# The last eight gathers without the wait between their fours, and a new order of steps from the last tile to the final attention

## What was changed

GpSimd no longer waits ahead of the last group of four gathers. On all engines the steps from the last tile on are reordered: the turn and convolutions of the last tiles come before values and cross scores of layer 2, the third projection comes before the second shift, two cross steps change places and banks, the last normalisations of layer 2 move in part from VectorE to ScalarE, and in the last layer key bias, values and scores take a new order. Bank assignments and waits follow the new order.

```diff
 PACE = 4
+PACED = 32
...
 CROSS = ((0, EARLY, EARLY, MIDDLE), (EARLY, EARLY + 1, 0, MIDDLE), (EARLY + 1, MIDDLE, 0, MIDDLE),
-         (0, EARLY, MIDDLE, TILES), (EARLY, MIDDLE, MIDDLE, TILES), (MIDDLE, MIDDLE + 1, 0, TILES), (MIDDLE + 1, TILES, 0, TILES))
+         (0, EARLY, MIDDLE, TILES), (MIDDLE, MIDDLE + 1, 0, TILES), (EARLY, MIDDLE, MIDDLE, TILES), (MIDDLE + 1, TILES, 0, TILES))
...
         acc = table_rest[:, :, :].rearrange("p k c -> p (k c)")[:, 0:EARLY * (C + 1)].rearrange("p (t c) -> p t c", c=C + 1)
-        joined = spare[:, 3072:3072 + 2 * (C + 1)].rearrange("p (t c) -> p t c", c=C + 1)
-        acc_at = 3072 + 2 * (C + 1)
+        acc_at = 3072
         acc_middle = spare[:, acc_at:acc_at + MIDDLE * (C + 1)].rearrange("p (t c) -> p t c", c=C + 1)
...
         def w3_bank(g):
-            return (b1, a0, a0)[g]
+            return (b1, a0, a1)[g]
         def qk2_bank(g):
...
         def cross_bank(n):
-            return (pc, pd, pc, pd, a1, pc, pd)[n]
+            return (pc, pd, pc, pd, pc, a1, pd)[n]
         def tr2_bank(n):
...
         def v3_bank(h):
-            return (b0, d1)[h]
+            return (d0, d1)[h]
         def o3_bank(t):
...
                     at, issued = t * DMA_TAPS + k, sum(map(dma_taps, range(t))) + k
-                    if issued and issued % PACE == 0:
+                    if 0 < issued <= PACED and issued % PACE == 0:
                         if k:
...
                     pe.wait_ge(spread_ready, PRODUCTS)
-                if g == 2:
-                    pe.wait_ge(acc_ready, EARLY)
                 first, end = GROUPS1[g]
...
                 pe.wait_ge(k2_copied, projected)
-                pe.wait_ge(v2_ready, projected)
-                if n >= 5:
-                    pe.wait_ge(cross_max, (3, 4)[n - 5])
-                elif n in (2, 3):
+                if n in (0, 5):
+                    pe.wait_ge(v2_ready, projected)
+                if n in (2, 3, 4):
                     pe.wait_ge(cross_max, n - 1)
+                elif n == 6:
+                    pe.wait_ge(cross_max, 4)
                 width = (key_end - key) * P
...
                 elif e == 5:
-                    pe.wait_ge(x2_added, len(GROUPS1))
+                    pe.wait_ge(acc_ready, EARLY)
                 elif e == 6:
...
             def l2_values_middle(t):
                 if t == EARLY:
-                    pe.wait_ge(cross_max, 5)
+                    pe.wait_ge(cross_max, 6)
                     pe.wait_ge(exp2_done, 7)
...
             def l2_turn(n):
-                pe.wait_ge(o2_early, n + 1)
+                pe.wait_ge(o2_late, (4, 6, 7)[n])
                 if n == 0:
-                    pe.wait_ge(o2_late, 2)
                     pe.wait_ge(exp2_done, len(EXPS2))
+                if n == 2:
+                    pe.wait_ge(o2_early, 1)
                 first, end = ENDS[n]
...
             def l3_v(h):
...
                     pe.wait_ge(scaled3, 3)
+                    pe.wait_ge(t3_low_ready, 1)
                     pe.wait_ge(x3_ready, len(ENDS))
...
-            def l3_scores(t):
-                if t == 0:
+            def l3_scores(t, parts=(0, 1, 2)):
+                if t == 0 and 0 in parts:
                     pe.wait_ge(t3_rounded, 1)
...
                     pe.wait_ge(exp3_done, t - 1)
-                for part, (q, k) in enumerate(((t3_high, x3_high), (t3_high, x3_low), (t3_low, x3_high))):
+                for part in parts:
+                    q, k = ((t3_high, x3_high), (t3_high, x3_low), (t3_low, x3_high))[part]
                     if t == 0 and part == 1:
...
                                                 stop=part == 2)
-                last.then_inc(s3_mm, 1)
+                if 2 in parts:
+                    last.then_inc(s3_mm, 1)
             def l3_turn(t):
                 pe.wait_ge(exp3_done, t + 1)
-                if t == 0:
-                    pe.wait_ge(v3_ready, 1)
-                else:
+                if t:
                     pe.wait_ge(pt_act, t)
...
             l2_values_early(0)
             l2_values_early(1)
             l2_project(1)
+            l1_turn(7)
             l2_values_early(2)
-            l1_turn(7)
+            l1_conv2(2)
+            l2_cross(0)
+            l1_conv3(2)
+            l2_cross(1)
             l2_values_early(3)
-            l2_cross(0)
-            l1_conv2(2)
-            l2_cross(1)
-            l1_conv3(2)
             l2_cross(2)
-            keep_warm(a1, 2)
+            pe.wait_ge(acc_ready, EARLY)
+            keep_warm(a0, 2)
+            l2_project(2)
             l2_shift(1)
-            l2_project(2)
             l2_shifted(4)
             l2_shifted(5)
-            pe.wait_ge(cross_max, 2)
-            keep_warm(d0, 2)
             l2_cross(3)
             l2_cross(4)
             l2_cross(5)
             l2_shifted(6)
             l2_shifted(7)
             l2_shifted(8)
+            l2_cross(6)
             l2_values_middle(4)
-            l2_cross(6)
             l2_values_middle(5)
             l2_values_middle(3)
             l2_shift(2)
             l2_values_middle(0)
+            l2_values_middle(1)
             l2_shifted(9)
             l2_shifted(10)
             l2_shifted(11)
             l2_shifted(12)
-            l2_values_middle(1)
             l2_values_middle(2)
             l2_shifted(13)
             l2_shifted(14)
...
             keep_warm(a1, 7)
             l3_biases()
             l3_folded_queries()
+            l3_key_bias()
+            l3_scores(0, (0, 1))
+            l3_scores(1, (0,))
+            l3_scores(0, (2,))
+            l3_scores(1, (1, 2))
             l3_v(0)
-            l3_scores(0)
-            l3_key_bias()
-            l3_scores(1)
+            l3_turn(0)
             l3_v(1)
-            l3_turn(0)
             l3_scores(2)
             l3_turn(1)
             l3_values(0)
...
-            def l2_norm_late(n):
-                act.wait_ge(inv2_done, 1)
-                t = MIDDLE + n
-                nc.scalar.activation(oT[:, t, :], oz_pair(0)[:, n, 0:C], ACT.Copy, scale=inv2[:, t:t + 1]).then_inc(o2_late, 1)
+            def l2_norm(t):
+                n = [t in range(*pair) for pair in LAST_PAIRS].index(True)
+                act.wait_ge(inv2_done, n + 1)
+                sums_of = oz_pair(0)[:, t - MIDDLE, 0:C] if n == 0 else acc_middle[:, t, 0:C]
+                nc.scalar.activation(oT[:, t, :], sums_of, ACT.Copy, scale=inv2[:, t:t + 1]).then_inc(o2_late, 1)
             def l3_weights():
...
             l1_end(1)
             l2_keep_early(1)
             l2_project(1)
+            l1_turn(7)
             l2_keep_early(2)
-            l1_turn(7)
-            l2_keep_early(3)
             l1_conv2(2)
             l1_end(2)
+            l2_keep_early(3)
+            l2_project(2)
             l2_shift(1)
-            l2_project(2)
             l2_exp(4)
             l2_exp(5)
             l2_exp(6)
...
             l2_scale()
             l2_exp(14)
             l2_exp(15)
-            l2_norm_late(0)
-            l2_norm_late(1)
+            l2_norm(6)
+            l2_norm(7)
+            l2_norm(4)
+            l2_norm(5)
+            l2_norm(0)
+            l2_norm(1)
             load_table(ACT.Sqrt, 1)
             l3_sum(0)
             l3_squares(0)
+            l2_norm(3)
             l3_round(1)
             l3_sum(1)
             l3_squares(1)
...
             l3_deviation()
             load_table(ACT.Exp, 2)
             l3_folded_queries()
-            l3_v(0)
             l3_residual()
             l3_exp(0)
-            l3_v(1)
             l3_exp(1)
             l3_turn(0)
+            l3_v(0)
+            l3_v(1)
             l3_turn(1)
             l3_exp(2)
             l3_values(0)
...
                 own = slice(*LAST_PAIRS[n])
-                nc.vector.tensor_tensor(joined, oz_pair(n), acc_middle[:, own, :], ALU.add)
-                dve.drain()
-                nc.vector.reciprocal(as_columns(inv2[:, own]), joined[:, :, C:C + 1])
-                dve.drain()
-                nc.vector.tensor_tensor(oT[:, own, :], joined[:, :, 0:C], as_columns(inv2[:, own]).to_broadcast([P, 2, C]),
-                                        ALU.mult).then_inc(o2_early, 1)
-                dve.drain()
+                to = acc_middle[:, own, :]
+                nc.vector.tensor_tensor(to, oz_pair(n), to, ALU.add)
+                dve.drain()
+                nc.vector.reciprocal(as_columns(inv2[:, own]), to[:, :, C:C + 1]).then_inc(inv2_done, 1)
+                dve.drain()
+
+            def l2_norm_early():
+                t = LAST_PAIRS[3][0]
+                nc.vector.tensor_scalar(oT[:, t, :], acc_middle[:, t, 0:C], inv2[:, t:t + 1], None, ALU.mult).then_inc(o2_early, 1)
             def l2_end(n):
...
             l2_project(1)
             l2_used(0)
             l2_cross(0)
+            l1_end(2)
             l2_cross(1)
             l2_cross(2)
-            l1_end(2)
             l2_shift(1)
             l2_project(2)
```

(11 more changed lines are left out.)

## The computation

```python
x = L0(x)   # self-attention, q/k/v of 32 channels, + x
x = L1(x)   # 1x1 conv, deformable 3x3 conv (offsets and mask computed), 1x1 conv, + x, relu
x = L2(x)   # self-attention, q/k of 16 channels, v of 128: gamma * out + x
x = L3(x)   # group norm, self-attention of 128 channels, projection, (x + out) / sqrt(2)

def _dcn(h, woff, boff, w2, b2):                 # in L1, 9 taps a position
    samp = _bilinear(h, y, x) * mask[:, None]    # 4 corners a tap, at computed positions
    return einsum('bckhw,ock->bohw', samp, w2) + b2
def _L2(x, wq, bq, wk, bk, wv, bv, gamma):
    attn = softmax(einsum('bnq,bqm->bnm', q, k))
    return gamma * einsum('bcm,bnm->bcn', v, attn) + x
def _L3(x, gn_w, gn_b, Wq, bq, Wk, bk, Wv, bv, Wp, bp):
    h = group_norm(x)
    w = softmax(einsum('bcn,bcm->bnm', q, k) * C ** -0.5)
    return (x + nin(einsum('bnm,bcm->bcn', w, v), Wp, bp)) / sqrt(2)
```

## The kernel as it stood

| what | value |
|---|---|
| time, median of 3 runs | 184.45 us (184.32 to 184.93) |
| profiled execution | 184.23 us |
| its span, slowest core (core 3) | 182.4 us |
| spans of the cores 0 to 7 | 176.4, 181.9, 178.2, 182.4, 177.6, 177.3, 178.3, 177.8 us |
| PE (TensorE matmul) busy on core 3 | 166.3 us (91%) |
| DVE (VectorE), ACT (ScalarE), POOL (GpSimd) busy | 107.5, 79.0, 50.8 us |
| chain that ended last | PE 73%, DVE 11%, ACT 9%, issue 3% |
| third skip addition (DVE, core 3) | starts at 123.09 us, takes 0.47 us |
| table load for the square root (ACT, core 3) | starts at 143.90 us, takes 1.28 us |
| 40 gathers on GpSimd | 40.1 us, 1002 ns each |

### Profiler output for the unedited kernel

How to read it: one execution, slowest core, us unless ns; L and a number is a source line. 1 busy time by engine, 2 the same in 40 slices (tenths; PEclk the granted TensorE clock), 3 DMA queues, 4 the chain that set the end, 5 groups by cost and what they waited for, 6 DMA issues and landing times.

```text
span 182.4 us, 2996 instructions; the slowest of 8 cores (176.4 to 182.4 us)
## 1 busy us (share of the span) xinstructions
PE 166.3 (91%) x1121; PEld 103.4 (57%) x1121; DVE 107.5 (59%) x259; ACT 79.0 (43%) x161; POOL 50.8 (28%) x60
## 2 busy tenths in 40 slices
PE   7989999989999999999989996985879959998994
PEld 2655542786446444343445444953769835777993
DVE  1778860286989789608745681464642476466531
ACT  3844476265721211212035253527538565417440
POOL 3050000000754855755754572006000060100000
PEclk9969999999999999999999998799999995899999
DMA  4610000002111111111111211000000000000001
GB/s 149 214 73 0 4 0 0 2 5 58 32 43 43 38 38 43 43 31 43 47 43 29 58 33 30 0 0 0 4 0 0 0 0 2 4 0 0 4 2 58
DMA packets 2641, 5.33 MB, mean 29 GB/s; under 512 B 834, under 2 KB 1474, under 8 KB 2498
## 3 DMA queue, kind: packets, MB, share of 16 engines
q0 software_dynamic: 1280, 2.62, 5.2%
q1 hardware_dynamic: 1058, 1.99, 3.5%
q10 hardware_dynamic: 288, 0.52, 0.8%
HBM read 4.61 MB, written 0.52 MB: 28 GB/s over the span
## 4 chain that ended last, share of the span: by engine, by line
PE 73%; DVE 11%; ACT 9%; issue 3%; DMA 2%; DVEq 2%; ACTq 0%
PE pc L713 14%; PE pa L888 4%; PE pq L696 3%; PE pq L591 3%; PE pd L1006 3%; PE pq L713 3%; PE pq L762 2%; PE pc L605 2%; PE pa L524 2%; PE pc L524 2%; PE pd L605 2%; DVE neg_parts L1760 2%; PE pq L888 2%; DMA x<-x_dram 2%; PE pq L993 2%
## 5 line engine op out<-in xcount | busy, mean ns | idle before, releaser
L499 POOL DMA_INDIRECT got<-cell_table,rows_all x40 | 40.1, 1002 | 56.9 <-DMA cell_table<-tabS 32.1
L713 PE MATMUL pc<-hots,table 128*128 128x512 bf16 x144 | 33.3, 380 | 0.0
L713 PEld LDWEIGHTS pc<-hots,table 128*128 128x128 bf16 x144 | 13.3, 98 | 16.4 <-issue 1.7
L1669 DVE TENSOR_SCALAR hots<-asked,wts 128x512 bf16<-128x512 f16 x64 | 18.9, 366 | 0.1
L888 PE MATMUL pa<-vT,expT 128*128 128x129 f32 x84 | 11.2, 284 | 0.6 <-DVE neg_parts L1760 0.5
L888 PEld LDWEIGHTS pa<-vT,expT 128*128 128x128 f32 x84 | 10.6, 200 | 1.5 <-DVE neg_parts L1760 0.9
L1264 ACT ACTIVATE expT<-pq 128x512 f32<-128x512 f32 x16 | 8.8, 599 | 5.2 <-PE pq L591 5.0
L1223 ACT ACTIVATE spread<-pa 128x512 f32<-128x512 f32 x8 | 4.8, 597 | 14.3 <-PE pa L734 12.0
L1223 ACT ACTIVATE samplesT<-pa 80x256 f32<-80x256 f32 x8 | 3.0, 375 | 13.9 <-PE pa L754 13.9
L1711 DVE TENSOR_TENSOR product<-pc,spread 128x512 f32<-128x512 f32 x6 | 4.2, 692 | 6.2 <-ACT spread L1223 5.7
L1006 PE MATMUL pd<-hots 128*128 128x128 f32 x64 | 7.8, 275 | 0.0
(11 more groups left out here) (341 smaller groups left out, 330.3 us busy)
## 6 DMA issues: line engine op xcount, KB each, us to landing
wts<-weights_dram SPq DMA_DIRECT2D x1, 1260.0 KB, 5.6
got<-cell_table,rows_all POOLq DMA_INDIRECT x40
x<-x_dram ACTq DMA_DIRECT2D x2, 256.0 KB, 3.8
cell_table<-tabS SPq DMA_DIRECT2D x4, 64.0 KB
out_dram<-hots SPq DMA_DIRECT2D x1, 128.0 KB, 1.8
out_dram<-hots SPq DMA_DIRECT2D x2, 64.0 KB, 1.6
wts<-weights_dram SPq DMA_DIRECT2D x1, 96.5 KB, 3.7
wts<-weights_dram SPq DMA_DIRECT2D x1, 71.0 KB, 3.2
```

Source lines behind the costliest of these rows:

```text
L499: nc.gpsimd.indirect_dma_start(got[:, t, k, :], None, table, bass.IndirectOffsetOnAxis(ap=rows_all[:, at:at + 1], axis=0)).then_inc(got_se ...
L713: last = nc.tensor.matmul(gathered_bank(i), table16[:, k, n, :], hots[:, i % SLOTS, k, :], start=k == 0 and n == 0, stop=k == TCHUNKS - 1 ...
L1669: nc.vector.tensor_scalar(hots[:, i % SLOTS, k, :], asked[:, copied(a, h) - 1, :], wt("cell_ids")[:, k:k + 1], None, ALU.is_equal).then_in ...
```

## Expected

A dense TensorE chain with short hand-offs to VectorE and ScalarE on the slowest cores was taken as the bound. Order terms summed to about +0.2 us, the clock to 0.7 us won on average: 184.0 us, from 181.0 to 186.0.

## Timing with the edit

Run time went up by 1.6%.

The kernel became slower. On the chip of the first measurement the median went from 184.38 us to 187.57 us; the ratio is 1.0157, with a 95% interval from 1.0103 to 1.021.

The account below looks back on a forecast made before the run.

Parts of the forecast that it names:

- the last gathers: GpSimd's last four gathers: going about 1.7 us sooner, off the dense chain, buys nearly nothing by itself.
- keep the clock up: TensorE's tail: the new order takes waits out; chance one in three, 0.7 us on average, of about 2 us.
- the late table load: Second tail: ScalarE's 1.28 us load moves behind the normalisations; with late value products, a slow core may halve clock: 185.6 us.
- The reordered steps: All order changes together: -0.4 + 0.5 - 0.3 + 0.4, about +0.2 us of work.
- conv2 holds back the first cross scores: After the third skip addition moves ahead of two maxima: first cross scores held back by about 0.6 us.
- relu after conv2 to the last shift: x2's last two tiles about 1 us earlier, against conv2's delay and shift behind four projection copies: 0.4 us won.
- last shift to the first inverse: 1.03 us wait before last cross maximum goes, but middle value products start later: about 0.5 us back.
- first inverse to the group norm's bias: Second tail, table load moved behind the normalisations: 0.3 us won, which the wait behind the warming matmuls may swallow.
- first maximum of the last layer: Last stage: key bias no longer makes VectorE wait 1.61 us before it, worth 0.65 us.
- second half of the values in the dense stretch: Last stage: 1.05 us that ran while TensorE waited for first exponentials now in its dense stretch; 0.4 us lost.
- the value products that set the shift: 3.5 us of middle value products start one maximum later and set the next shift: about 0.5 us back.

## Looking back

### Why the prediction was wrong

**The gathers were priced at nothing.** The prediction said that the last gathers are off the path because VectorE starts on tile 7's samples at 113.55 us with no wait on a DMA, and that letting four of them go about 1.7 us sooner "buys nearly nothing by itself". The first half was right for the slowest core. The step that failed is the silent second half: that what is off the path costs nothing. Taking GpSimd's wait ahead of the last four gathers away in the old program, with nothing else changed, made it 189.61 us beside 183.85 (5.8 us slower), and putting it back into the new one made it 185.25 us beside 190.14 (4.9 us faster). The loss of that wait is the main cause of the measured slowdown from 184.38 to 187.57 us. The wait had looked like lost time of an idle engine, but it kept the unbroken runs of gathers at four; with eight, signals between engines came late on one die. What it is that catches up in the pause is not shown.

**How it costs.** With eight gathers in an unbroken run, TensorE's signal to ScalarE for the first shift comes late on the four cores of one die: 6.32 us from VectorE's cast to ScalarE's copy on core 7, against 2.02 on the undisturbed cores and on every core of the kernel before. That is 4.3 us. TensorE then stood idle (0.71 us of work in 4), its granted clock fell to 0.50, and the next stage took 6.58 us instead of 4.07, another 2.5 us. From the cast to its end core 7 took 79.9 us, 5.9 us more than the 74.0 of the undisturbed cores. On core 6, which ended last by 0.1 us (185.8), the signal was 3.0 us late and the way from cast to end 4.6 us longer. The time is the slowest core's, and it rose by only 3.2 us, since before the change other cores ended last, with losses of their own (182.4 us).

**The clock.** The prediction gave the new order a one in three chance to keep the clock up in the last 40 us, 0.7 us on average, and named a slow core through the late table load as the way to a worse time. The clock was not kept up there: between 144 and 168 us it fell on four of the eight cores after the change and on three before it. Core 6, the slowest after the change, is one of the four. In these windows of its trace the second number is TensorE's busy time, and the third from the end is the granted clock:

```profile
152.00:156.00 4.00, 2.52 (x16) 1.19 (x14) 2.22 (x7) 3.99 (x14) 2.57 (x2) 1.00 0.00 0
...
160.00:164.00 4.00, 3.86 (x17) 3.10 (x16) 2.09 (x4) 1.39 (x2) 0.00 (x0) 0.72 0.01 4
```

TensorE worked 2.52 us of the first window and was granted 0.72 in the later one. Whether the table load had a part in that no run shows. But the fall that goes with the loss is another one: it followed the late signal, in the window from 112 to 116 us on core 7, more than 30 us ahead of the table load there (152.13 us).

**The reordered steps are worth near nothing, as counted, but in part by luck.** I count from ScalarE's copy of the first shift to the end, on dies without a hold-up, in four profiled executions of the new order (with and without the wait): 72.0 us on average over 16 cores, 71.1 to 73.0. With the old order, in three: 72.3 us over 12 cores, 71.2 to 73.6. The old order with its last wait moved is left out (73.6 us over 4 cores), since its last gather starts 5.9 us or more behind that copy, and 4.0 to 4.2 us behind it in the kernel before. The prediction had +0.2 us for this and the traces give -0.3, less than the spread of the cores. The single terms, measured on core 2 after the change and core 5 before it:

| term | predicted | measured, new against old order |
|---|---|---|
| conv2 holds back the first cross scores (skip addition to first cross maximum) | +0.6 | 6.06 against 5.47 us: +0.6 |
| relu after conv2 to the last shift, the row above included | -0.4 | 19.97 against 21.41 us: -1.4 |
| last shift to the first inverse | +0.5 | 10.29 against 8.74 us: +1.5 |
| first inverse to the group norm's bias | -0.3 | 10.22 against 10.62 us: -0.4 |
| first maximum of the last layer (from the low half of its queries to the maximum's end) | -0.65 | 2.82 against 3.73 us: -0.9 |
| second half of the values in the dense stretch (first maximum to the third tile's turn) | +1.05 | 8.85 against 7.96 us: +0.9 |

From the second row on they add up to +0.2 predicted and -0.3 measured. The second and third were both mis-sized, by 1 us each and in opposite directions, and their cancelling is luck. The chain showed where, in the timeline of after on core 1:

```profile
127.84 0.68 DVE L1768 TENSOR_REDUCE neg_parts<-pa 128x2 f32<-128x512 f32 x1
...
128.43 1.21 DVE L1768 TENSOR_REDUCE neg_parts<-pd 128x1 f32<-128x1024 f32 x1
...
128.57 3.39 PE L887 MATMUL pa<-vT,expT 128*128 128x129 f32 x28 [0.52 <-DVE neg_parts L1768]
129.75 0.18 DVE L1775 TENSOR_REDUCE neg_rows<-neg_parts 128x8 f32<-128x24 f32 x1
```

The last maximum follows the one before it with no wait, where it waited 1.03 us before the change, so VectorE has the shift ready soon after 129.75. But the 28 value matmuls start at 128.57 and hold TensorE for 3.39 us, until 131.96, and only then does it turn the shift. What the earlier maxima won, about 1.4 us, is given back there: the gain became a wait of the shift behind TensorE's queue. The prediction had this mechanism, the value products that set the shift, but priced both the gain (0.4 us) and the loss (0.5 us) about 1 us too low.

**What stays open.** Whether the new order costs something over the whole chip: between before and the new order with the wait the ratio is 1.0107 (1.0045 to 1.0169), the medians are 185.25 and 185.40 us, and the cores of the die without late signals show no loss (72.0 against 72.3 us, above). And why the signal is late. In the trace the semaphore's increment is recorded with ScalarE's start (0.02 us ahead of it on core 6), 3 us behind the end that the profile models for the matmuls; whether the increment or its record is late at the source can't be seen. No kernel that keeps eight gathers in a run but changes their semaphores was tried. Each wait that ends a run also waits until the gathers before it have landed, so the runs don't tell the length of the unbroken run from the number in flight. And every execution here comes with a record of its cores' events, so none tells whether the recording has a part in the delay.

### What to carry to other kernels

A pause in a stream of gathers may be doing work even where the gathers are off the critical path and their engine looks idle: an unbroken run of eight delayed another engine's signal by 3.0 to 4.9 us, and a run of twelve by 7.5 to 8.2. Before a pacing wait is removed, try that one line alone and look at every core, since the core that the page shows may not be the one that is hit. And when a maximum or an evacuation is moved earlier, ask what TensorE has queued ahead of the step that uses it.

### What the runs showed of the hardware that I had not expected

- In each of the eight profiled executions one die, now one and now the other, is affected: its cores hold far fewer records of DMA completions. In after the cores 0 to 3 have 833 to 835 such records and the cores 4 to 7 have 452 to 510; in before it was the cores 0 to 3, with 479 to 514 against 833 and 834. All the late signals told above stand on the affected die. On the other die every five gathers leave 80 records in before and after (78 or 79 in three of 64 groups). The Trainium skill, page "DMA: Bandwidth & Descriptors", section "Why a DMA increments its semaphore by 16 and not by 1", says that a DMA issued by GpSimd's software has all 16 engines post an increment each, and the trace agrees: 80 records for five gathers in most groups. So an unbroken run sends 16 increments every 1.2 us (the spacing of the gathers, 107.42 to 108.66 us on core 7). That they crowd out TensorE's increment on that die is my reading; the missing records fit it, and no run shows it directly.
- A run of four gathers isn't free there either. In before, ScalarE's wait for the relu behind the convolution one group earlier (it starts at 89 to 93 us) was 2.22 us on the cores 4 to 7 and 2.78 to 3.62 us on the affected cores 0 to 3. And on the two cores that ended last, the relu behind the second convolution came late after the last four gathers. Timeline of before, core 3:

```profile
109.65 0.64 PE L762 MATMUL pq<-samplesT,wts 80*32 80x128 f32 x8
109.66 0.94 POOL L499 DMA_INDIRECT got<-cell_table,rows_all  x1 [0.27 <-issue]
...
111.63 0.45 ACT L1330 ACTIVATE h<-pq,bn_t,bn_s 64x128 f32<-64x128 f32 x1 [1.47 <-PE pq L762]
```

  From the shift's copy to this relu it took 5.35 us on core 3 and 5.24 on core 1, against 4.07 on the cores 4 to 7, 1.2 to 1.3 us more; on the cores 0 and 2 it was 0.5 and 0.4 us more. So even before the change the two cores that ended last carried a small delay of this kind.
- In the runs of eight, the late signal was given once the sixth or the seventh gather had started: on core 4 of after TensorE ended at 104.35 us, and the sixth gather starts at 104.23. A signal given at the fourth was on time (ScalarE's copy at 104.83 us on core 7, whose fifth gather starts at 104.99).
